# K's half of the convolution input: VectorE from the projection's banks, or GpSimd from the SBUF copy

**Trace summary.** One profiled execution on the slowest core, in us unless ns is written; L12 is line 12 of the kernel. 1 busy time (PEld: TensorE's weight loads), 2 busy tenths in 40 slices (PEclk: granted clock), 3 DMA queues, 4 the chain that ended last, 5 costly groups with the idle time before them and its releaser, 6 DMA issues.

```text
span 521.0 us, 21695 instructions
## 1 busy us (share of the span) xinstructions
PE 506.9 (97%) x9130; PEld 410.3 (79%) x9130; DVE 404.3 (78%) x1252; ACT 304.4 (58%) x866; POOL 197.0 (38%) x272
## 2 busy tenths in 40 slices
PE   6998999999999999999999999999999999999986
PEld 6886787878787878878787878787887878787865
DVE  6599669696968778786969696877878696969775
ACT  3877438475564838282847556483828284755851
POOL 4858213234341514333323434151433333343340
PEclk9999999999999999999999999999999999999998
DMA  8920826080807253352708080725335270800002
GB/s 291 378 82 4 323 75 281 15 355 3 345 24 284 86 211 157 132 238 71 299 15 353 7 349 19 277 92 211 158 135 234 69 301 13 356 5 11 4 2 82
DMA packets 18289, 82.68 MB, mean 159 GB/s; under 512 B 3728, under 2 KB 7056, under 8 KB 9744
## 3 DMA queue, kind: packets, MB, share of 16 engines
q1 hardware_dynamic: 18192, 81.29, 39.8%
HBM read 80.24 MB, written 1.05 MB: 156 GB/s over the span
## 4 chain that ended last, share of the span: by engine, by line
PE 90%; DVE 6%; issue 1%; DMA 1%; ACT 1%; POOL 0%; SPq 0%; DVEq 0%; ACTq 0%; POOLq 0%
PE bank L467 26%; PE bank L487 11%; PE bank L627 11%; PE bank L508 10%; PE bank L661 9%; PE bank L614 7%; PE bank L588 3%; PE bank L650 3%; PE bank L476 2%; PE bank L639 2%; PE bank L709 2%; PE bank L560 2%; DVE g_l L1137 1%; PE bank L715 1%; PE bank L674 1%
## 5 line engine op out<-in xcount | busy, mean ns | idle before, releaser
L412 POOL TENSOR_TENSOR prob_pad<-prob_pad,rloc 128x384 f32<-128x384 f32 (+1 forms) x128 | 99.7, 800 | 279.2 <-DVE rloc L1195 279.2
L882 ACT ACTIVATE prob_pad<-s_neg,ncol 128x192 f32<-128x192 f32 (+1 forms) x256 | 112.2, 440 | 12.9 <-DVE ncol L1123 11.4
L1064 DVE TENSOR_TENSOR kvb<-bank,pos_T 64x512 f32<-64x512 f32 x120 | 82.4, 687 | 2.8
L1123 DVE CUSTOM_DVE_ANT_0 s_neg<-bank,mask_l 128x192 f32<-128x192 f32 (+1 forms) x256 | 75.4, 345 | 7.7 <-PE bank L508 5.4
L467 PE MATMUL bank<-xr_h,pw_h 128*128 128x512 f32 x192 | 79.8, 415 | 0.4 <-POOL pw_l L329 0.4
L467 PE MATMUL bank<-xr_l,pw_h 128*128 128x512 f32 x192 | 75.2, 392 | 0.0
L467 PE MATMUL bank<-xr_h,pw_l 128*128 128x512 f32 x192 | 74.9, 390 | 0.0
L487 PEld LDWEIGHTS bank<-conv_w,kvb 128*32 128x32 f32 x4096 | 59.4, 110 | 12.8 <-issue 12.7
L487 PE MATMUL bank<-conv_w,kvb 128*32 128x64 f32 x4096 | 67.3, 220 | 0.0
L898 ACT COPY turned_pt<-bank 128x512 f32<-128x512 f32 (+1 forms) x97 | 50.1, 554 | 14.6 <-PE bank L614 14.6
L1201 DVE TENSOR_TENSOR acc<-acc,bank 128x512 f32<-128x512 f32 x64 | 43.9, 687 | 17.9 <-PE bank L661 17.1
(11 more groups left out here) (185 smaller groups left out, 968.4 us busy)
## 6 DMA issues: line engine op xcount, KB each, us to landing
conv_w<-in_conv_dram SPq DMA_DIRECT2D x64, 1024.0 KB, 9.4
proj_w<-in_proj_dram SPq DMA_DIRECT2D x16, 384.0 KB, 4.0
raw<-in_w_dram SPq DMA_DIRECT2D x2, 1024.0 KB, 7.7
out_w<-in_L_attn_w_out_dram SPq DMA_DIRECT2D x16, 128.0 KB, 2.1
acc<-in_x_dram SPq DMA_DIRECT2D x4, 256.0 KB, 3.8
out_dram<-acc SPq DMA_DIRECT2D x4, 256.0 KB, 2.2
pos_T<-in_pos_dram SPq DMA_DIRECT2D x1, 960.0 KB, 21.5
conv_b<-in_bias_dram SPq DMA_DIRECT2D x16, 16.0 KB, 12.1
```

The costliest lines, as they stand in the source:

```text
L412: pool.tensor_tensor(out=prob[:, b % 4, :, lo:KW], in0=prob[:, b % 4, :, lo:KW], in1=rloc[:, b].unsqueeze(2).broadcast_to([P, 2, KW - lo]) ...
L882: act.activation(prob[:, b % 4, h, lo:KW], s_neg[:, b % 2, h, lo:KW], ACT.Exp, bias=ncol[:, b, h:h + 1], scale=-1.0, accum_out=lsum[:, b, ...
L1064: dve.tensor_tensor(out=kvb[r, :, c:c + NB // 2], in0=ps[r, :].rearrange("p (n t) -> p t n", t=CBS), in1=pos, op=ALU.add).then_inc(bd2_rea ...
L1123: ins = dve.tensor_tensor_reduce(out=s_neg[:, b % 2, h, lo:KW], in0=p_sim[h][:, (b % 2) * 256 + lo:(b % 2) * 256 + KW], in1=mask_l[:, 1 if ...
```

**Timings so far.**

| what | value |
|---|---|
| time, median of 3 runs | 521.86 us (521.65 to 523.41) |
| the profiled execution: time, span | 522.82 us, 521.0 us |
| TensorE busy over the span | 506.9 us (97%) |
| VectorE, ScalarE, GpSimd busy over the span | 404.3 us (78%), 304.4 us (58%), 197.0 us (38%) |
| 100 to 480 us (380.00 us): TensorE busy | 379.94 us |
| 100 to 480 us: VectorE, ScalarE, GpSimd busy | 301.38, 220.35, 134.77 us |
| 100 to 480 us: granted TensorE clock | 1.00 of full speed |
| chain of work that ended last, by engine | TensorE 90%, VectorE 6% |
| builds on VectorE (L1064) | 120, 82.4 us in all |
| K's second copy by ScalarE (L915), one pair | from 220.64 us, 0.59 us long |

**Reference program.**

```python
q, k, v = jnp.split(x @ w_qkv, 3, axis=-1)
kb = (k + jnp.tile(k_pos, (1, nc, 1))).reshape(b, H, nc, CBS, DH)
vb = (v + jnp.tile(v_pos, (1, nc, 1))).reshape(b, H, nc, CBS, DH)
ck = jnp.einsum('bhnti,hoit->bhno', kb, kc_w) + kc_b[None, :, None, :]
cv = jnp.einsum('bhnti,hoit->bhno', vb, vc_w) + vc_b[None, :, None, :]
...
csim = jnp.einsum('bhid,bhjd->bhij', q, ck) * SCALE
cattn = jax.nn.softmax(csim, axis=-1)
comp = jnp.einsum('bhij,bhjd->bhid', cattn, cv)
local = local_attention(q, k, v)
out = (cw[..., 0:1] + cw[..., 1:2]) * local + cw[..., 2:3] * comp
```

**Patch.** For pairs 1 to 15, the K part of `kvb` is built by GpSimd from `k_T`, after ScalarE's copy of it and after GpSimd's split of the output weights. VectorE builds the V part alone, and ScalarE's copies of K no longer wait for a build. The semaphore of the builds becomes two, one for each part. The first pair (pair 0) is built by GpSimd in both kernels.

```diff
@@ gpsimd, pair @@
                 pool.tensor_tensor(out=ow_l[:], in0=out_w[s][:], in1=ow_h[:], op=ALU.subtract).then_inc(ow_split, 1)
+                if prep:
+                    pool.wait_ge(ow_split, pr.p * 2 + 2)
+                    for half in range(2):
+                        pool.wait_ge(emptied[half], pr.ordinal(f"k{half}"))
+                        for h in range(2):
+                            r = slice(64 * h, 64 * h + 64)
+                            src = k_T[pr.nxt][r, 512 * half:512 * half + 512].rearrange("p (n t) -> p t n", t=CBS)
+                            pos = pos_T[r, pr.p + 1, 0].unsqueeze(2).broadcast_to([64, CBS, NB // 2])
+                            o = 16 * h + NB // 2 * half
+                            pool.tensor_tensor(out=kvb[r, :, o:o + NB // 2], in0=src, in1=pos, op=ALU.add).then_inc(kb_ready, 1)
+                            pool.wait_ge(kb_ready, pr.p * 4 + 2 * half + h + 1)
                 if pr.p < NP - 1:
                     scale(2)
                     scale(3)
@@ tensor, pair @@
-                pe.wait_ge(bd2_ready, p * 8 + 8)
+                pe.wait_ge(kb_ready, p * 4 + 4)
+                pe.wait_ge(vb_ready, p * 4 + 4)
@@ scalar, pair @@
                 def built(n):
-                    act.wait_ge(bd2_ready, p * 8 + 2 * n)
+                    act.wait_ge(vb_ready, p * 4 + 2 * n)
...
                     if name == "k1":
-                        built(2)
                         last = act.copy(k_T[pr.nxt][:, 512:1024], ring[1][:])
                     elif name == "v1":
-                        built(4)
+                        built(2)
...
-                built(1)
                 evac("k0")
...
-                built(3)
+                built(1)
                 evac("v0")
@@ vector, pair @@
-                    build(p + 1, int(name[0] == "v"), b, ring[b])
+                    build(p + 1, 1, b, ring[b])
...
                 row_scale(0, 2)
-                build_from("k0")
-                build_from("k1")
                 scores(p, 2)
                 scores(p, 3)
```

More of the change, by code:

```diff
@@ L181, in layer @@
         emptied = [sem(f"ring_emptied{n}") for n in range(2)]
-        bd2_ready, bd_ready, conv_done, conv_evac = sem("bd2_ready"), sem("bd_ready"), sem("conv_done"), sem("conv_evac")
+        kb_ready, vb_ready, bd_ready, conv_done, conv_evac = sem("kb_ready"), sem("vb_ready"), sem("bd_ready"), sem("conv_done"), sem("conv_evac")
         csT_done, csT_evac = sem("csT_done"), sem("csT_evac")
@@ L1064, in build @@
                     dve.tensor_tensor(out=kvb[r, :, c:c + NB // 2], in0=ps[r, :].rearrange("p (n t) -> p t n", t=CBS),
-                                      in1=pos, op=ALU.add).then_inc(bd2_ready, 1)
+                                      in1=pos, op=ALU.add).then_inc(vb_ready, 1)
             dve.wait_ge(rms_in, 16)
```

**After the run.** New time over old: 1.0173, so slower.

The changed kernel takes 532.45 us (median of 4 runs, 531.70 to 532.76), the kernel before 522.63 us in the same comparison (4 runs, 521.65 to 525.63). It is slower by 9.8 us by the medians (their ratio is 1.0188). The ratio estimated from all runs is 1.0173, 95% interval 1.0144 to 1.0201, which is 7.5 to 10.5 us of 522.63. The span of the profiled execution went from 521.0 to 530.8 us.

What follows compares the result with a forecast made beforehand. TensorE was taken to bound the kernel. Removed waits and builds gave 0 to -0.05 us per pair, added GpSimd builds fit their slack: -0.4 us over 15 pairs, so 521.4 us, range 519.0 to 523.2 us.

Steps and rivals of the forecast that it cites:

- TensorE sets the time: In the steady stretch TensorE is busy 379.94 of 380.00 us, so only changes in its waiting win or lose time.
- ScalarE's idle time of 6.17 us and VectorE's 2.8 us per pair: Idle ahead of ScalarE's first K copy, and VectorE's 4 x 0.69 us of builds: removing them gains close to nothing.
- The forecast's caution about the 0.28 us: At TensorE's weight load for cs_T: a load waiting for no engine also idles 0.28 us, so close to no gain.
- Four builds at 1.37 us: On GpSimd, 5.5 us per pair plus 0.2 us of waits, fitting the 5.78 us in which it is free.
- both slacks: GpSimd's builds end 1.3 us before the convolution wants them; its scalings end 1.2 us before the probabilities' turning.
- The way to the other side: Builds at 1.9 us put scalings 0.9 us behind TensorE's need, about 535 us; chance of over 0.5% slower 0.09.

**Why the prediction was wrong.**

The main cause: with all of K's builds (K plus its position, written to the convolution's input) on GpSimd, the fourth is still running when VectorE comes to subtract the row maxima of the compressed scores, an instruction with both operands in SBUF. It took 1.21 us in place of 0.42 us in each of 15 pairs, and it lies on the path to TensorE. With the maxima moved to PSUM and all of the change kept, the kernel took 523.1 us and not 532.45; with GpSimd's four builds added to the old kernel, their result unused, it took 533.3 us; with only two of the four on GpSimd it took 523.7 us. The kernel before took 523.6 us beside these three.

The forecast was 521.4 us, between 519.0 and 523.2, with no difference as the likeliest. Its steps:

- **TensorE sets the time, and only waits of TensorE matter.** Right. Its busy time moved by 0.3 us, the span by 9.8 us, and 9.4 us of that are new waits in one place, where TensorE turns V back to token order.
- **ScalarE's idle time of 6.17 us and VectorE's 2.8 us per pair are worth nothing when removed.** Right in its result. With the maxima in PSUM and the rest of the change kept, the ratio to the kernel before was 0.9998, interval 0.9974 to 1.0023. The reading that the 6.17 us were mostly for the builds was wrong: 4.49 us of them stayed, as a wait for TensorE's projection. The forecast's caution about the 0.28 us ahead of TensorE's weight load for `cs_T` (the compressed scores, to be turned back) held: ScalarE's copy of them came 0.19 us earlier, and the load was as idle and started at the same place, 7.41 us ahead of the convolution. The load's idle time put down to this copy is 4.2 us over 15 pairs in both kernels.
- **Four builds at 1.37 us with 0.2 us of waits in all between them, from 0.8 to 6.5 us after GpSimd's low split begins.** Right: 5.67 us for four, from 0.80 to 6.47 us after it. The convolution started 1.30 us after the last build, as forecast. The scalings of the probabilities did not start with the end of the builds: they waited another 0.79 us for their factor, which VectorE computes behind the held subtraction, and ended 1.11 us before TensorE turned the probabilities, itself 0.64 us late. In the steady pairs neither the convolution nor this turning waited for GpSimd.
- **"If VectorE's traffic stretches the builds to 1.5 us, both slacks still hold."** This is the step that failed: it asked only what VectorE does to GpSimd. The builds were not stretched (1.34 to 1.38 us each), but VectorE was held up under them. The missing term, put at nothing without being named, is what GpSimd's new 5.7 us do to each VectorE instruction that falls into them: +0.78 us on one, less the 0.09 us by which it started earlier, gives 0.69 us, and of that 0.64 us reached TensorE; times 15 pairs, 9.6 us.
- **The way to the other side was the builds stretched to 1.9 us, with 535 us.** The time is near by luck (532.45 us measured), the mechanism is not the one: it had GpSimd's scalings of the probabilities late at TensorE, and the trace has ScalarE's copy of q1 late.

What could have been read beforehand, in the trace of the kernel before: first the place.

```profile
225.40 0.43 DVE L1270 TENSOR_TENSOR c_s<-c_s,c_m 128x256 f32<-128x256 f32 x1
227.81 0.57 ACT L920 ACTIVATE q_T<-bank 128x512 f32<-128x512 f32 x1
228.55 0.71 PE L476 MATMUL bank<-ident,v_T 64*128 64x64 f32 x16
```

The subtraction began at 225.40 us, and the forecast had the builds until 226.2 us, so the two overlap. ScalarE's copy of q1 ended at 228.38 us, and TensorE's turning of V began 0.17 us later. In the changed kernel, where TensorE did wait for that copy, it began 0.15 us after its end (204.21 and 204.36 us), so the path had almost no slack.

Then the price. At the start of the same trace VectorE's subtraction of two SBUF tiles meets four additions of GpSimd, and later it runs alone:

```profile
35.47 6.44 POOL L371 TENSOR_TENSOR acc<-acc,b_r 128x512 f32<-128x512 f32 x4 [5.64 <-DVE raw L1095]
```

```profile
35.86 1.52 DVE L1134 CAST g_h<-s_neg 128x512 fp32r<-128x512 f32 x1
37.41 1.66 DVE L1137 TENSOR_TENSOR g_l<-s_neg,g_h 128x512 fp32r<-128x512 f32 x1
38.99 1.77 DVE L1137 TENSOR_TENSOR g_l<-v_T,g_h 128x512 fp32r<-128x512 f32 x1
...
61.81 0.42 DVE L1134 CAST g_h<-s_neg 128x512 fp32r<-128x512 f32 x1
62.27 0.69 DVE L1137 TENSOR_TENSOR g_l<-s_neg,g_h 128x512 fp32r<-128x512 f32 x1
```

The subtraction takes 1.66 and 1.77 us there and 0.69 us alone. The cast, which reads one SBUF tile and writes another, takes 1.52 us there and 0.42 us alone: not only instructions with two operands in SBUF are held.

The Trainium skill bears on this: its page "SBUF — State Buffer", section "Who interferes with whom", says that VectorE and GpSimd share one pair of SBUF ports as an exclusive lock, and that a VectorE instruction with two SBUF inputs contends with a GpSimd instruction that reads SBUF: the later one stands still until the first is done. The traces here agree: the subtraction ended 0.28 and 0.30 us after the build that it met. The same section says that a VectorE instruction with at most one SBUF input outside the modes in which VectorE uses both pairs of ports itself doesn't contend with GpSimd, and the trace agrees on this too. VectorE's builds of V (one operand in PSUM) took 0.69 us, the reduction in front of the subtraction 0.42 us and the subtraction with its second operand in PSUM 0.42 us, all while builds ran.

**What to carry to other kernels.**

Before moving work to GpSimd, lay its new stretch over VectorE's timeline and mark each VectorE instruction there that takes two operands from SBUF, and each cast from SBUF to SBUF. Here such an instruction lasted until the GpSimd instruction under way had ended. Then ask for its slack. When a kernel slows although no engine on the path got more work, compare the durations of the instructions that the diff leaves alone: here the wait was booked as busy time, and no list of waits named its cause. The cure can be small: half of the work moved, or 16 columns of one operand kept in PSUM, each brought back the whole loss. Neither was faster than the kernel before, as TensorE had been busy throughout.

**What the runs showed of the hardware.**

- A VectorE instruction with both operands in SBUF that met one of GpSimd's builds lasted until the build's end or shortly after it, however short it is alone: 0.42 us became 1.13 to 1.27 us, and 0.16 us became 0.32 to 0.38 us.
- It went by the operands, not by the load: the same subtraction over the same 256 columns took 0.42 us under a build once its 16 maxima lay in PSUM.
- A cast of 128x512 from SBUF to SBUF took 1.52 us under a GpSimd addition, and 0.42 us alone.
- A GpSimd memset, which only writes, did not hold VectorE: a subtraction of two SBUF tiles of 128x512 that started under it took 0.69 us, as alone; the same under a GpSimd addition took 1.66 us.
- GpSimd paid nothing where its build had started first: 60 builds of the changed kernel took 1.341 to 1.377 us, against 1.357 to 1.380 us for the four K builds of pair 0.
